# One group's layer-norm statistics a tile later, and the last tile's transposes in another bank

## The chip, the cores and the metric

The kernel runs on one core of one Trainium2 chip. The metric is the device time of one execution in microseconds. Three runs of the kernel before gave 315.44, 316.03 and 316.64 us, median 316.03.

## The reference

The input x has 16 sequences of 256 tokens of 128 features, 4096 tokens in all. Each token is layer-normalised to xn. From xn two things are computed and multiplied:

```python
xn = _layernorm(x, axis=-1)                 # mean and variance over 128 features
s = _L0_attn_ref(xn, ...)                   # two complex linear recurrences along the sequence, then sigmoid(h @ W_gate + b_gate) * h
g = _silu(_L0_ffn_ref(xn, ...))             # top-2 of 8 experts per token
x = x + s * g
```

In the expert part, `logits = xn @ Wg + bg`, the two largest are kept, their softmax weights scale the token's row, and each chosen expert computes `(silu(r @ W1) * (r @ W3)) @ W2` with a hidden size of 512. All matrix products are done in about float32 precision, as sums of products of a high and a low part.

## The kernel before

The tokens are worked in four groups q = 0 to 3 of 1024 (eight columns of 128 tokens). For each group, VectorE (DVE) takes `bn_stats` of the eight columns (`statistics`, line 797), joins them (`means`, `variance`: eight `bn_aggr` and one addition that writes `var_eps`), GpSimd (POOL) raises that to the power -0.5 (`inverse_deviation`, line 520, tile `rstd`), DVE forms minus mean times deviation (`shift_of_mean`, line 812, tile `nmr`), and ScalarE (ACT) writes the normalised columns (`normed`, line 630, two halves of four). TensorE (PE) then transposes them (`tokens`), multiplies by the router's weights (`logits`) and by the recurrence's (`project`, tile `u`), mixes along the sequence by a matrix (`mix`, tile h), transposes h (`turn`), and forms the gate (`gate`, `back`).

The routed rows, scaled by their weights on ACT (`weighted_rows`, line 667), are scattered by POOL to regions of DRAM sorted by expert (line 542). They come back as 71 tiles of 128 rows: 34 worked one at a time, 15 pairs, and 7 at the end. The hidden layer of a tile t goes: load the rows (SyncE's queue, SP), transpose them on PE, split them into a high part (ACT) and a low part (DVE, `row_lo`, line 1128), multiply by W1 and W3 (PE, `up`, lines 1429 to 1431), silu (ACT), product (DVE, `multiplied`, line 1134), transpose (PE, `transpose_hidden`, line 1461), split again (ACT line 748, DVE line 1144), multiply by W2 (PE, `down`, lines 1485 and 1486), reduce (DVE, line 1153), scatter to DRAM (POOL, line 551). PE works tile j's `up` and then tile j-1's transposes and tile j-2's `down`.

The groups 2 and 3 are not prepared ahead. Their work is hung between the tiles by tables keyed by tile: `STATS_AT` says at which tile the statistics of a group begin (four columns in that tile, four in the next, means and variance in the one after), `NORM_AT` from which tile ACT normalises it, and `STEPS` after which tile PE does which step. Every engine has its own instruction list in a fixed order. On DVE, the work of tile t comes in this order: what follows the step of the tile before (`after_step`), `spread(t)` (the statistics), `multiplied`, then four `small_step`s with two small instructions each, between which `row_lo` of the next tile, the low hidden part of the tile before and the reduction stand. On ACT it is: `after_step`, silu, the next row's high part, the hidden high part of the tile before, and then `spread(t)` with `normed` and `weighted_rows`.

The transposed rows go to PSUM bank 4 in every tile. The transposed hidden activations of the last seven tiles go to bank 0 (`turned_bank`, line 341); PE may write there only when DVE has read the tile before's low part out of it (`hidt_lo_done`).

Of the kernel before, what the change touches and what calls it, by code (L numbers as in the profile page):

```python
# [60 lines left out]
J = len(UNITS)  # L61
# [4 lines left out]
FIRST_PAIR, WEIGHTS = OPENS[LONE], 3  # L66
# [29 lines left out]
    28: (("turn", 3),), 29: (("gate", 3),), 30: (("back", 3),),  # L96
}

STATS_AT = {2: 0, 3: 8}
NORM_AT = {2: 4, 3: 12}  # L100
ROUTE_AT = {2: 8, 3: 17}

# [22 lines left out]
def share(table, q, t):  # L125

    at, counts = table[q]
    first = (K * GT // 2 if q == 1 else 0) + sum(counts[:max(t - at, 0)])
    return range(first, first + (counts[t - at] if 0 <= t - at < len(counts) else 0))
# [6 lines left out]
def sent_down(j):  # L136

    if UNITS[j] == 1:
        return [j - 1] if j and UNITS[j - 1] == 2 else [j - 2] if j > 1 and UNITS[j - 2] == 1 else []
    return [j - 2, j - 1] if UNITS[j - 1] == 1 else [j - 1]  # L140


def build(nc, x, w_re0, b_re0, w_im0, b_im0, w_re1, b_re1, w_im1, b_im1, w_gate, b_gate,
# [11 lines left out]
    with ctx:  # L155
# [3 lines left out]
        def sem(name):  # L159
            return ctx.enter_context(nc.semaphore(name))  # L160
# [96 lines left out]
        banks = [ctx.enter_context(nc.psum_tensor(f"bank{i}", [P, 512], F32)) for i in range(8)]  # L257
# [49 lines left out]
        hidt_ready, hidt_hi_done, hidt_lo_done = sem("hidt_ready"), sem("hidt_hi_done"), sem("hidt_lo_done")  # L307
# [24 lines left out]
        def turning(j):  # L332

            n = UNITS[:j].count(2) % 2
            return banks[2 * n], banks[2 - 2 * n]
# [5 lines left out]
        def turned_bank(j):  # L341


            return banks[7] if j == FIRST_PAIR - 1 else turning(j)[1]

        def y_bank(j):

# [165 lines left out]
        def _(pool):  # L513
# [6 lines left out]
            def inverse_deviation(q):  # L520
                pool.wait_ge(var_done, q + 1)
                if q:
                    for half in range(2):
                        pool.wait_ge(xn_done[half], HT4 * q)
                pool.tensor_tensor(rstd[:], var_eps[:], half_power[:], ALU.pow).then_inc(rstd_done, 1)

            def row_ids(q, half):
                n = half * HALF
                if q:
                    half_sent(pool, q - 1, half)  # L530
                pool.iota(rows[:, n:n + HALF, D].bitcast(U32), [[1, GT // 2], [TOK, K]], base=q * GT + n // K,
                          channel_multiplier=NT).then_inc(ids_done, 1)

            def scatter_row(q, n):
                i, slot = n // K, n % K
                if n == 0:
                    pool.wait_ge(idx_done, q + 1)
                if n % HALF == 0:
                    pool.wait_ge(ids_done, 2 * q + n // HALF + 1)
                pool.wait_ge(row_done, q * ROWS + n + 1)  # L540
                at = slot * GT + i
                pool.indirect_dma_start(  # L542
                    out=rows_dram[:, :],
                    out_offset=bass.IndirectOffsetOnAxis(ap=slot_row[:, q % 2, at:at + 1], axis=0),
                    in_=rows[:, n], in_offset=None).then_inc(sent_by(q, n), 16)
# [37 lines left out]
            for q in range(2):  # L583
                if q:
                    row_ids(q, 0)
                for n in range(HALF if q else ROWS):
                    scatter_row(q, n)
            inverse_deviation(2)
            for j in range(J + 1):
                for t in range(TILE[j], TILE[j] + UNITS[j]) if j < J else ():  # L590
                    for q in ROWS_SENT:
                        for n in share(ROWS_SENT, q, t):
                            if n % HALF == 0:
                                row_ids(q, n // HALF)
                            scatter_row(q, n)
                    for q, at in STATS_AT.items():
                        if t == at + 2 and q > 2:
                            inverse_deviation(q)
                for d in sent_down(j) if j < J else (J - 2, J - 1):
                    scatter_result(d)  # L600

# [194 lines left out]
        def _(dve):  # L796
# [15 lines left out]
            def shift_of_mean(q):  # L812
                dve.wait_ge(rstd_done, q + 1)
                if q:
                    dve.wait_ge(xn_done[1], HT4 * q)
                    if q > 1:
                        dve.wait_ge(xn_done[0], HT4 * q)
                dve.scalar_tensor_tensor(out=nmr[:], in0=moments[:, q % 2, :, 0], scalar=-1.0, in1=rstd[:],
                                         op0=ALU.mult, op1=ALU.mult).then_inc(nmr_done, 1)
# [281 lines left out]
            def small_step(t, s):  # L1101

                for n in range(s * EACH, (s + 1) * EACH):
                    for q, at in ROUTE_AT.items():
                        step = (t - at) * 4 * EACH + n
                        if step >= CHOSEN:
                            step = max(step - PAUSE, CHOSEN) if step >= CHOSEN + PAUSE else ROUTE_STEPS
                        if 0 <= step < ROUTE_STEPS:
                            routing(q, step)
                    for g, at in PLAN_AT.items():  # L1110
                        if 0 <= (t - at) * 4 * EACH + n < PLAN_STEPS:
                            planning_step(g, (t - at) * 4 * EACH + n)
                    for g, at in REST_AT.items():
                        if 0 <= (t - at) * 4 * EACH + n < REST_STEPS:
                            plan_rest(g, (t - at) * 4 * EACH + n)
                if s == 3 and t + 1 in NORM_AT.values():
                    shift_of_mean(next(q for q, at in NORM_AT.items() if at == t + 1))

            def spread(t):

                for q, at in STATS_AT.items():
                    if at <= t < at + 2:
# [16 lines left out]
            def hidden_lo(j):  # L1139
                for half in range(UNITS[j]):  # L1140
                    t = TILE[j] + half
                    dve.wait_ge(hidt_hi_done, t + 1)
                    hi, lo = hidden(j, half)
                    dve.tensor_tensor(lo, (bank_of(j, half) if UNITS[j] == 2 else turned_bank(j))[:], hi.bitcast(F32),  # L1144
                                      ALU.subtract).then_inc(hidt_lo_done, 1)
# [13 lines left out]
            for j in range(J):  # L1159
                t, alone = TILE[j], j and UNITS[j - 1] == 1  # L1160
# [56 lines left out]
        def _(pe):  # L1217
# [243 lines left out]
            def transpose_hidden(j):  # L1461
                t, bank = TILE[j], turned_bank(j)
                pe.wait_ge(hid_done, t + 1)
                pe.wait_ge(hidt_lo_done, t)
                if j == FIRST_PAIR - 1:
                    pe.wait_ge(idx_done, NG)
                    pe.wait_ge(count_seen, NG + 1)
                for c in range(NC):
                    mm = pe.transpose(bank[:, c * P:(c + 1) * P], hid[:, t % 2, c * P:(c + 1) * P], ident[:])  # L1469
                mm.then_inc(hidt_ready, 1)  # L1470
# [29 lines left out]
            for j in range(J):  # L1500
                t, alone, follows = TILE[j], j and UNITS[j - 1] == 1, j + 1 < J
# [71 lines left out]
```

## Time and profile before

| | us |
|---|---|
| median of three runs | 316.03 |
| the profiled execution, its own time | 315.75 |
| its span, first to last instruction | 314.0 |
| PE busy | 289.3 (92%) |
| DVE busy | 230.4 (73%) |
| ACT busy | 171.0 (54%) |
| POOL busy | 149.1 (47%) |

The span is 1.75 us shorter than the execution's time. Times in rows count from the span's start. Of a busy engine the profile gives the time its instructions cover. Matmuls overlap and their ends are modelled, so PE's busy time says that it had work in flight and not that it ran at its peak.

### The profile page before, as it was taken

Reading aid. Unit: us, or ns where it says so; the run is one execution under the profiler, and the core shown is the slowest. Engines: PE = TensorE matmul, PEld = TensorE weight load, DVE = VectorE, ACT = ScalarE, POOL = GpSimd, SP = SyncE. Lnnn points to the kernel's source line nnn. Section 1 sums busy time; section 2 is a strip of 40 time slices with the busy share of each in tenths; the row PEclk is TensorE's granted clock in tenths of the full one; section 3 lists DMA queues with packets and bytes.
Section 4 is the critical chain, followed back from the end, with each engine's and each line's share of the span. In section 5 each row is a group of like instructions: output and inputs, shape, how many; then the busy total and the mean of one; then the engine's idle time right before and its main releaser. Section 6 shows DMA issues by size and latency. Waiting matters only on the chain.

```text
span 314.0 us, 6542 instructions
## 1 busy us (share of the span) xinstructions
PE 289.3 (92%) x1973; PEld 255.7 (81%) x1973; DVE 230.4 (73%) x614; ACT 171.0 (54%) x361; POOL 149.1 (47%) x172
## 2 busy tenths in 40 slices
PE   8885795999999999999999998999999999997983
PEld 8774754899987989889998888999999999786331
DVE  3898887998598795768776785786776777574086
ACT  2889557576255975466646654455455554442031
POOL 2448878677114666376656742234344343334010
PEclk9955599999999999999999999999999999999998
DMA  6959714036210151112419649759786834940696
GB/s 188 348 174 324 224 49 145 29 90 181 70 33 20 42 153 51 36 43 69 109 52 154 181 126 352 247 194 319 263 287 243 312 99 151 335 133 13 226 382 195
DMA packets 42797, 52.17 MB, mean 166 GB/s; under 512 B 5622, under 2 KB 33530, under 8 KB 40844
## 3 DMA queue, kind: packets, MB, share of 16 engines
q1 hardware_dynamic: 36428, 40.57, 41.8%
q0 software_dynamic: 4320, 8.43, 8.1%
q10 hardware_dynamic: 2016, 2.76, 2.5%
q8 instruction: 18, 0.29, 0.4%
q14 instruction: 15, 0.12, 0.1%
HBM read 22.20 MB, written 14.26 MB: 116 GB/s over the span
## 4 chain that ended last, share of the span: by engine, by line
PE 65%; DVE 13%; issue 6%; ACT 6%; DMA 4%; POOL 2%; SPq 1%; POOLq 0%; DVEq 0%
PE bank L1485 12%; PE bank L1429 5%; PE bank L1438 5%; PE bank L1431 5%; PE bank L1430 5%; PE bank L1469 4%; PE bank L1440 4%; PE bank L1439 4%; PE bank L1486 4%; PE bank L1220 3%; PE bank L1221 3%; PE bank L1222 3%; PE bank L1531 3%; DMA early<-in_L_attn_x 3%; PE bank L1405 2%
## 5 line engine op out<-in xcount | busy, mean ns | idle before, releaser
L551 POOL DMA_INDIRECT y_dram<-stage,row x71 | 69.5, 978 | 104.4 <-DVE stage L1153 89.9
L542 POOL DMA_INDIRECT rows_dram<-rows,slot_row x64 | 68.4, 1068 | 25.3 <-issue 15.0
L735 ACT ACTIVATE stage<-bank 128x512 f32<-128x512 f32 x71 | 42.4, 598 | 69.4 <-PE bank L1431 40.2
L1485 PE MATMUL bank<-ew,hid_t 128*128 x284 | 73.0, 340 | 1.3 <-DVE stage L1153 0.7
L1485 PEld LDWEIGHTS bank<-ew,hid_t 128*128 128x128 f32 x284 | 53.4, 188 | 1.7 <-issue 1.6
L748 ACT ACTIVATE hid_t<-bank 128x512 fp32r<-128x512 f32 x71 | 40.8, 598 | 10.6 <-PE bank L1469 7.9
L1137 DVE TENSOR_TENSOR stage<-bank,stage 128x512 f32<-128x512 f32 x41 | 28.1, 686 | 17.5 <-PE bank L1431 17.0
L1429 PE MATMUL bank<-ew,row_t_hi 128*128 x82 | 34.6, 422 | 4.7 <-DVE row_t_lo L1131 4.5
L1486 PE MATMUL bank<-ew,hid_t 128*128 x164 | 36.4, 222 | 0.0
L1137 DVE TENSOR_TENSOR bank<-bank,stage 128x512 f32<-128x512 f32 x30 | 21.0, 699 | 17.8 <-PE bank L1440 17.7
L1431 PE MATMUL bank<-ew,row_t_hi 128*128 x82 | 32.3, 394 | 0.0
L1430 PE MATMUL bank<-ew,row_t_lo 128*128 x82 | 32.2, 392 | 0.0
L1144 DVE TENSOR_TENSOR hid_t<-bank,hid_t 128x512 fp32r<-128x512 f32 x41 | 28.0, 682 | 5.1 <-ACT hid_t L748 5.1
L1486 PEld LDWEIGHTS bank<-ew,hid_t 128*128 128x128 f32 x164 | 31.4, 191 | 0.0
L1153 DVE TENSOR_REDUCE stage<-bank 128x128 f32<-128x256 f32 (+1 forms) x56 | 27.1, 485 | 1.9 <-PE bank L1486 1.9
L1486 PE MATMUL bank<-ew,xt 128*128 x120 | 26.6, 222 | 0.0
L1469 PE MATMUL bank<-ident,stage 128*128 128x128 f32 x164 | 24.6, 272 | 0.6 <-DVE hid_t L1144 0.6
L729 ACT ACTIVATE row_t_hi<-bank 128x128 fp32r<-128x128 f32 (+1 forms) x56 | 17.1, 306 | 12.8 <-PE bank L1405 12.4
L1438 PE MATMUL bank<-row_t_hi,u 128*128 128x256 f32 x80 | 23.0, 287 | 0.7 <-DVE xt L1144 0.7
L1486 PEld LDWEIGHTS bank<-ew,xt 128*128 128x128 f32 x120 | 22.9, 191 | 0.0
L1429 PEld LDWEIGHTS bank<-ew,row_t_hi 128*128 128x128 f32 x82 | 15.4, 188 | 8.9 <-issue 6.9
L1469 PEld LDWEIGHTS bank<-ident,stage 128*128 128x128 f32 x164 | 19.1, 140 | 4.2 <-issue 0.7
(178 smaller groups left out, 703.4 us busy)
## 6 DMA issues: line engine op xcount, KB each, us to landing
u<-ew SPq DMA_DIRECT2D x10, 1024.0 KB, 5.0
mix<-ew SPq DMA_DIRECT2D x5, 1024.0 KB, 5.5
stage<-in_L_ffn_W SPq DMA_DIRECT2D x15, 256.0 KB, 4.9
early<-in_L_attn_x SPq DMA_DIRECT2D x7, 512.0 KB, 4.8
row<-rows_dram SPq DMA_DIRECT2D x41, 64.5 KB, 2.0
xn_dram<-early SPq DMA_DIRECT2D x4, 512.0 KB, 4.0
u<-xn_dram SPq DMA_DIRECT2D x4, 512.0 KB
ew<-y_dram SPq DMA_DIRECT2D x8, 256.0 KB, 6.9
```

Source lines behind the costliest of these rows:

```text
L542: pool.indirect_dma_start(out=rows_dram[:, :], out_offset=bass.IndirectOffsetOnAxis(ap=slot_row[:, q % 2, at:at + 1], axis=0), in_=rows[:, ...
L551: pool.indirect_dma_start(out=y_dram[:, :], out_offset=bass.IndirectOffsetOnAxis(ap=row[:, k, D:ROW].bitcast(U32), axis=0), in_=y[:, t % Y ...
L735: act.activation(silu[:, t % 2], bank[:], ACT.Silu).then_inc(silu_done, 1)
L748: act.activation(hidden(j, half)[0], (bank_of(j, half) if UNITS[j] == 2 else turned_bank(j))[:], ACT.Copy).then_inc(hidt_hi_done, 1)
L1137: dve.tensor_tensor(to, bank[:], silu[:, t % 2], ALU.mult).then_inc(hid_done, 1)
L1429: pe.matmul(to, rt_hi[:, 0:P], hi, start=True, stop=False)
L1430: pe.matmul(to, rt_lo[:, 0:P], hi, start=False, stop=False)
L1431: pe.matmul(to, rt_hi[:, 0:P], lo, start=False, stop=True).then_inc(ready, 1)
L1438: pe.matmul(to, hi, rt_hi[:], start=True, stop=False, skip_group_check=True)
L1469: mm = pe.transpose(bank[:, c * P:(c + 1) * P], hid[:, t % 2, c * P:(c + 1) * P], ident[:])
L1485: pe.matmul(to, hi[:, at:at + P], w[c], start=(c == 0), stop=False, skip_group_check=True)
L1486: mm = pe.matmul(to[:, 0:D], lo[:, at:at + P], w[c][:, 0:D], start=False, stop=(c == NC - 1), skip_group_check=True)
```

## The change

The third group is q = 2. Its statistics begin at tile 1 in place of tile 0, so that their halves stand in tiles 1 and 2 and means and variance in tile 3. POOL's `inverse_deviation(2)` moves from ahead of the tile loop into tile 3. `shift_of_mean` of the groups 2 and 3 moves from the last small step of the tile before their `normed` (tiles 3 and 11) to the first small step of `normed`'s own tile (tiles 4 and 12). The last tile's hidden activations are transposed in bank 4, and PE no longer waits there for the low part of the tile before.

```diff
-STATS_AT = {2: 0, 3: 8}
+STATS_AT = {2: 1, 3: 8}
...
-            return banks[7] if j == FIRST_PAIR - 1 else turning(j)[1]
+            return banks[7] if j == FIRST_PAIR - 1 else banks[4] if j == J - 1 else turning(j)[1]
...
-            inverse_deviation(2)
             for j in range(J + 1):
                 for t in range(TILE[j], TILE[j] + UNITS[j]) if j < J else ():
+                    for q, at in STATS_AT.items():
+                        if t == at + 2:
+                            inverse_deviation(q)
                     for q in ROWS_SENT:
...
-                    for q, at in STATS_AT.items():
-                        if t == at + 2 and q > 2:
-                            inverse_deviation(q)
...
-                if s == 3 and t + 1 in NORM_AT.values():
-                    shift_of_mean(next(q for q, at in NORM_AT.items() if at == t + 1))
+                if s == 0 and t in NORM_AT.values():
+                    shift_of_mean(next(q for q, at in NORM_AT.items() if at == t))
...
-                pe.wait_ge(hidt_lo_done, t)
+
+                pe.wait_ge(hidt_lo_done, t if j < J - 1 else t - 1)
```

DVE's list from the end of the preparation into tile 1, before (`stage` is the hidden product, `row_t_lo` the low part of tile 1's row, `u` here the low part of the transposed h; `taken`, `used`, `base` and `hop` are small instructions of the plan of tiles):

```order
94 L854 TENSOR_TENSOR early<-bank,h_bias 128x4x128 [waits w_lo_done,h_ready]
95 L801 BN_STATS stats<-early 128x6 [waits x_in0]
96 L801 BN_STATS stats<-early 128x6 x3
97 L1137 TENSOR_TENSOR stage<-bank,stage 128x512 [waits c_ready,silu_done]
98 L1026 TENSOR_SCALAR taken<-tile_end 1x8 [waits planning,planned]
99 L1029 TENSOR_TENSOR used<-used,taken 1x8 [waits planning]
100 L1131 TENSOR_TENSOR row_t_lo<-bank,row_t_hi 128x128 [waits rt_hi_done]
```

The same place in the changed kernel, as far as the first half of the statistics (the line numbers are lower by one there):

```order
94 L853 TENSOR_TENSOR early<-bank,h_bias 128x4x128 [waits w_lo_done,h_ready]
95 L1136 TENSOR_TENSOR stage<-bank,stage 128x512 [waits c_ready,silu_done]
96 L1025 TENSOR_SCALAR taken<-tile_end 1x8 [waits planning,planned]
97 L1028 TENSOR_TENSOR used<-used,taken 1x8 [waits planning]
98 L1130 TENSOR_TENSOR row_t_lo<-bank,row_t_hi 128x128 [waits rt_hi_done]
99 L1030 TENSOR_TENSOR used<-used,taken 1x7 [waits planning]
100 L1032 TENSOR_SCALAR base<-used 1x1 [waits planning]
101 L1034 TENSOR_TENSOR hop<-used 1x7 [waits planning]
102 L1036 TENSOR_SCALAR hop<-hop 1x7 [waits planning]
103 L860 TENSOR_TENSOR u<-bank,u 128x512 [waits ht_hi_done] x2
104 L800 BN_STATS stats<-early 128x6 [waits x_in0]
105 L800 BN_STATS stats<-early 128x6 x3
```

The wait for x left its place ahead of tile 0's product and stands behind the low parts of h, in the place where the second half of the statistics stood.

DVE's list at the end of tile 3 and in tile 4, before:

```order
142 L1153 TENSOR_REDUCE stage<-bank 128x128 [waits y_ready]
143 L818 SCALAR_TENSOR_TENSOR nmr<-moments,rstd 128x8 [waits xn_done0,xn_done1,rstd_done]
144 L841 TENSOR_TENSOR u<-bank,u 128x512 [waits u_hi_done] x2
145 L1137 TENSOR_TENSOR stage<-bank,stage 128x512 [waits c_ready,silu_done]
146 L969 COPY counts<-bank 1x8 [waits count_ready]
147 L979 CAST padded<-counts 1x8 [waits planning]
148 L1131 TENSOR_TENSOR row_t_lo<-bank,row_t_hi 128x128 [waits rt_hi_done]
```

And in the changed kernel:

```order
142 L1152 TENSOR_REDUCE stage<-bank 128x128 [waits y_ready]
143 L840 TENSOR_TENSOR u<-bank,u 128x512 [waits u_hi_done] x2
144 L1136 TENSOR_TENSOR stage<-bank,stage 128x512 [waits c_ready,silu_done]
145 L968 COPY counts<-bank 1x8 [waits count_ready]
146 L978 CAST padded<-counts 1x8 [waits planning]
147 L817 SCALAR_TENSOR_TENSOR nmr<-moments,rstd 128x8 [waits xn_done0,xn_done1,rstd_done]
148 L1130 TENSOR_TENSOR row_t_lo<-bank,row_t_hi 128x128 [waits rt_hi_done]
```

`nmr` passed the low parts of u, tile 4's product and two small instructions, and stands just ahead of tile 5's row.

POOL's list around the third group's deviation, before:

```order
36 L542 DMA rows_dram<-rows,slot_row 35072x129 [waits row_done] x7
37 L525 TENSOR_TENSOR rstd<-var_eps,half_power 128x8 [waits xn_done1,xn_done0,var_done]
38 L531 IOTA rows 128x8 [waits sent0_late,sent0_1]
39 L542 DMA rows_dram<-rows,slot_row 35072x129 [waits row_done,ids_done]
40 L542 DMA rows_dram<-rows,slot_row 35072x129 [waits row_done] x3
41 L551 DMA y_dram<-stage,row 8192x128 [waits y_done]
```

And in the changed kernel:

```order
36 L542 DMA rows_dram<-rows,slot_row 35072x129 [waits row_done] x7
37 L531 IOTA rows 128x8 [waits sent0_late,sent0_1]
38 L542 DMA rows_dram<-rows,slot_row 35072x129 [waits row_done,ids_done]
39 L542 DMA rows_dram<-rows,slot_row 35072x129 [waits row_done] x3
40 L551 DMA y_dram<-stage,row 8192x128 [waits y_done]
41 L525 TENSOR_TENSOR rstd<-var_eps,half_power 128x8 [waits xn_done1,xn_done0,var_done]
```

The deviation went behind one list of row numbers, four row scatters and the first result's scatter.

## Rows read from the trace of the kernel before

**Rows 1.** The page's chain that ended last: share of the span by engine.

```profile
PE 65%; DVE 13%; issue 6%; ACT 6%; DMA 4%; POOL 2%; SPq 1%; POOLq 0%; DVEq 0%
```

**Rows 2.** Stretch 54 to 74: length, busy by engine (count), clock, DMA share.

```profile
54.00:74.00 20.00, 20.00 (x135) 17.64 (x134) 19.27 (x76) 14.68 (x32) 14.66 (x16) 1.00 0.21 59
```

**Rows 3.** PE, tiles 1, 2: start, duration, instruction, [idle before <-releaser].

```profile
53.39 0.50 PE L1429 MATMUL bank<-ew,row_t_hi 128*128 x1 [1.89 <-DVE row_t_lo L1131]
...
56.85 0.49 PE L1429 MATMUL bank<-ew,row_t_hi 128*128 x1
```

**Rows 4.** Timeline of DVE, tiles 0 to 2.

```profile
51.33 0.87 DVE L801 BATCH_NORM_STATS2 stats<-early 128x6 f32<-128x128 f32 x4 [1.47 <-DMA early<-in_L_attn_x]
52.12 0.67 DVE L1137 TENSOR_TENSOR stage<-bank,stage 128x512 f32<-128x512 f32 x1
...
52.98 0.27 DVE L1131 TENSOR_TENSOR row_t_lo<-bank,row_t_hi 128x128 fp32r<-128x128 f32 x1
...
53.80 1.27 DVE L861 TENSOR_TENSOR u<-bank,u 128x512 fp32r<-128x512 f32 x2
55.00 0.85 DVE L801 BATCH_NORM_STATS2 stats<-early 128x6 f32<-128x128 f32 x4
...
56.44 0.27 DVE L1131 TENSOR_TENSOR row_t_lo<-bank,row_t_hi 128x128 fp32r<-128x128 f32 x1
...
58.36 0.62 DVE L806 BATCH_NORM_AGGREGATE moments<-stats 128x2 f32<-128x6 f32 x8
...
59.10 0.69 DVE L1137 TENSOR_TENSOR stage<-bank,stage 128x512 f32<-128x512 f32 x1
```

**Rows 5.** Timeline of ACT, tiles 0 and 1.

```profile
50.84 2.43 ACT L674 ACTIVATE rows<-early,weight 128x128 f32<-128x128 f32 x8
53.17 1.06 ACT L652 ACTIVATE u<-bank 128x512 fp32r<-128x512 f32 x2
```

**Rows 6.** Timeline of DVE, tiles 3 to 5.

```profile
65.57 0.14 DVE L818 SCALAR_TENSOR_TENSOR nmr<-moments,rstd 128x8 f32<-128x8 f32 x1
...
67.81 0.27 DVE L1131 TENSOR_TENSOR row_t_lo<-bank,row_t_hi 128x128 fp32r<-128x128 f32 x1
...
69.79 1.27 DVE L841 TENSOR_TENSOR u<-bank,u 128x512 fp32r<-128x512 f32 x2
...
72.09 0.27 DVE L1131 TENSOR_TENSOR row_t_lo<-bank,row_t_hi 128x128 fp32r<-128x128 f32 x1
```

**Rows 7.** Timeline of PE, tile 6.

```profile
72.50 0.49 PE L1429 MATMUL bank<-ew,row_t_hi 128*128 x1
```

**Rows 8.** Timeline of ACT, tiles 4 and 5.

```profile
67.55 1.64 ACT L635 ACTIVATE early<-early,nmr,rstd 128x128 f32<-128x128 f32 x4
69.09 1.05 ACT L646 ACTIVATE u<-bank 128x512 fp32r<-128x512 f32 x2
```

**Rows 9.** Timeline of POOL, the third group's deviation.

```profile
59.27 1.67 POOL L525 TENSOR_TENSOR rstd<-var_eps,half_power 128x8 f32<-128x8 f32 x1 [1.39 <-DVE var_eps L810]
```

**Rows 10.** The page's group of POOL's row scatters: busy, mean ns, idle before.

```profile
L542 POOL DMA_INDIRECT rows_dram<-rows,slot_row x64 | 68.4, 1068 | 25.3 <-issue 15.0
```

**Rows 11.** Timeline of ACT, tile 12.

```profile
103.63 1.64 ACT L635 ACTIVATE early<-early,nmr,rstd 128x128 f32<-128x128 f32 x4
```

**Rows 12.** Timeline of DVE, tile 12.

```profile
103.98 0.28 DVE L1131 TENSOR_TENSOR row_t_lo<-bank,row_t_hi 128x128 fp32r<-128x128 f32 x1
```

**Rows 13.** Timeline of PE, tile 15.

```profile
113.32 0.49 PE L1429 MATMUL bank<-ew,row_t_hi 128*128 x1 [0.28 <-DVE row_t_lo L1131]
```

**Rows 14.** Timeline of all engines, the last two tiles.

```profile
285.02 0.63 PE L1469 MATMUL bank<-ident,stage 128*128 128x128 f32 x4 [0.63 <-DVE hid_t L1144]
...
287.15 0.38 PE L1485 MATMUL bank<-ew,hid_t 128*128 x1 [0.63 <-DVE hid_t L1144]
...
289.51 0.97 POOL L551 DMA_INDIRECT y_dram<-stage,row  x1 [0.43 <-issue]
```

**Rows 15.** Timeline of DVE, beside POOL's deviation.

```profile
59.70 0.17 DVE L1000 TENSOR_TENSOR passed<-steps,tile_end 1x32 f32<-1x32 f32 x1
```

## The prediction

> **What bounds the kernel now.** I read first the page's chain that ended last: PE holds 65% of the span, DVE 13%, ACT 6% [rows 1]. Then the stretch in which the third group is prepared, 54 to 74: PE is busy for all 20.00 us at a granted clock of 1.00 (its upper level, 2.4 GHz), and DVE for 19.27 [rows 2]. So the bound is PE, but with DVE nearly full beside it: what DVE gets late there, PE gets late, unless the step has slack. The slack is read tile by tile from the timelines. PE's first product of a tile (L1429) needs the low part of the tile's row (`row_t_lo`, L1131). Where PE visibly idles for it, in tile 1, PE starts at 53.39 and the low part started at 52.98, 0.41 earlier [rows 3, 4]. Wherever this distance is 0.41, the tile hangs on DVE: tile 2 (56.44 to 56.85) [rows 3, 4] and tile 6 (72.09 to 72.50) [rows 6, 7]. Rows without an idle time can hide this, since PE's ends are modelled.
>
> **The wait at the start.** In tile 0 DVE stands 1.47 us for x and then takes four columns' statistics, 51.33 to 52.12, or 0.79; both stand ahead of tile 0's product, and PE idles 1.89 ahead of tile 1 [rows 3, 4]. The change takes both away from there, so PE can start tile 1 earlier by up to 1.89 (x has landed by 51.3, long before tile 1 asks for it). What is late next? ACT scales eight rows from 50.84 for 2.43 us, and only then, at 53.17, makes the high parts of h [rows 5]. DVE's low parts of h follow at 53.80, without idle before them [rows 4]. PE's gate step waits for these, and nothing in that chain looks at the statistics. Behind it, from 55.00, DVE takes four columns' statistics (before: the second four, now: the first), then tile 1's product, then tile 2's low part at 56.44 [rows 4]. So PE's start of tile 2, 56.85, stays where it was: the wait splits into shorter ones ahead of the gate and of tile 2. I cost this part at 0; its ends are 0 and -1.89.
>
> **The statistics in the full stretch.** Four columns less lie in the empty time, four more in the full one. Tile 1 takes as many as before. Tile 2 takes four (0.79) and loses means and variance (58.36 to 59.10, 0.74) [rows 4], +0.05. Tile 3 takes means and variance, +0.74. From tile 3 on DVE is thus 0.79 late, and [rows 2] leave it 0.73 us of idle time in the whole stretch, in pieces.
>
> **The shift of the mean, third group.** `nmr` stood at 65.57 and takes 0.14; now it stands just ahead of tile 5's row, which began at 67.81 [rows 6]. With the 0.79 it starts at 68.6 and ends at 68.7. ACT began to normalise at 67.55 [rows 8]; queued behind that instruction on ACT are the high parts of u, tile 5's silu and tile 6's row. Now it begins at 68.75, 1.2 late. The high parts of u follow 1.54 later (67.55 to 69.09) and take about 0.53 each (1.05 for two) [rows 8]: the first is there at 70.8. DVE's low parts of u began at 69.79 [rows 6]; with its own lateness it would be ready at 70.58, so it waits for ACT until 70.85, +1.06. From there it goes without a break to tile 6's low part, 72.09 to 73.15, and PE from 72.50 to 73.55. Ends: 0.79, if only DVE's lateness counts, and 1.2, ACT's; I take +1.05, where the two meet. PE's smaller loss in tile 4 lies inside it.
>
> **POOL's deviation.** It moves behind one list, four row scatters and one result's scatter. POOL was free at 59.27 - 1.39 = 57.88 [rows 9]. A scatter with the issue ahead of it is (68.4 + 15.0) / 64 = 1.30 us [rows 10]; five end at about 64.5, and `rstd` with its 1.67 [rows 9] at 66.2. `nmr` asks at 68.6, so 2.4 us are to spare: cost 0. The row scatters come 1.4 us earlier at first, and nobody waits for them there. If that cover goes, each microsecond over it goes to ACT and PE.
>
> One rule speaks against moving this instruction. The trace first: beside `rstd` (59.27 to 60.94) DVE ran `passed` at 59.70, with two operands in SBUF, in 0.17 us [rows 9, 15], so nothing held it. The Trainium skill, "SBUF — State Buffer", section "SBUF: two separate sides", says that such a DVE instruction and a GpSimd instruction that reads SBUF exclude each other for the whole instruction. By the row the sum stays; by the rule up to 1.67 us of DVE time would be added, a rival below.
>
> **The shift of the mean, last group.** `nmr` moves from tile 11 to just ahead of tile 13's row, at 103.98 [rows 12], and ends 0.14 later [rows 6]. ACT began to normalise at 103.63 [rows 11]; now at 104.2, +0.55. ACT goes on without a break to the high parts of u in tile 14, DVE to tile 15's low part, and PE idles for exactly that (0.28, released by `row_t_lo`) at 113.32 [rows 13]. Ends: 0, if ACT catches up in between, and 0.55; I take +0.55.
>
> **The last tile.** Its transposes wait 0.63 for the low part of the tile before, at 285.02; the last product waits 0.63 again, at 287.15, for what follows from them [rows 14]. Now the transposes go at once into bank 4, which nothing reads any more, and the product of the tile before takes their place at 285.02. ACT's and DVE's parts of the last tile move with the transposes, so does the last product, and there is room ahead of it (0.63 and the transposes' own 0.63). Ends: -0.63 and -1.26, as far as that room goes; since the next matmul starts before a modelled end, I take a little over the first, -0.75. POOL's last scatter (289.51) [rows 14] follows the last reduction, and the tail's loads follow it.
>
> **The sum.** 0 + 1.05 + 0 + 0.55 - 0.75 = +0.85, so 315.75 becomes 316.6. The profiled execution is 0.28 below the three runs' median of 316.03; against that it is 316.9. I predict 316.8, nearer the median, since that is of three runs and the profile of one.
>
> **The rivals.**
> First, the start's gain stays: PE keeps its 1.89 because the low parts of h come earlier than I think or because tile 2 has slack, and the later costs are swallowed by it. For it speaks that the largest single idle time of DVE there goes. Against it, ACT's 2.43 and the 0.41 in tile 2 [rows 3 to 5]. -1.89 - 0.75: 313.4. Chance 0.08.
> Second, the losses do not reach PE: the two `nmr` and the statistics are late only beside PE's work. For it speaks that PE shows no idle ahead of tile 6 [rows 7]; against it, the 0.41. Only -0.75 is left: 315.3. Chance 0.20.
> Third, the end's gain does not come, because the scatter and the tail's loads go at their own pace whatever the last product does: 316.03 + 1.6 = 317.6. Chance 0.13.
> Fourth, slower by a new wait: `rstd` is late, because the result's scatter ahead of it on POOL waits for tile 0's reduction. It decides from 2.4 us of lateness; 2 us beyond it would put +2 on ACT and PE: 318.9. Chance 0.06.
> Fifth, the exclusion at the port holds: one DVE instruction of tile 3 or 4 stands up to 1.67, 318.5. The skill's sentence is the one above. The row speaks against it. Chance 0.03.
> My forecast has 0.50.
>
> **Range and chances.** About 0.5%, 1.6 us, is what a measurement of this kernel can tell from no change, so faster means under 314.45 and slower over 317.6. Faster: the first rival and a little, 0.09. Slower: half of the third, the fourth, the fifth and the upper end of my own, 0.16. Same: 0.75. The range from 314.7 to 318.0 leaves out the first rival below and the fourth and fifth above with a little of the others, some 0.2. My own case's range is 316.0 to 317.5.
>
> **What would show it.** The statistics stand behind the low parts of h, with no wait for x; tile 1 starts before 52.5 on PE, and tile 2 at 56.8 as before, with PE idle ahead of the gate and of tile 2. Tile 6 starts near 73.5, and ACT idles about 1 us for `nmr` ahead of the normalising in tile 4. Tile 15 is about 1.6 later than 113.32. The last transposes come about 0.75 sooner, measured from the product before them, and PE does not idle for DVE ahead of them. I am wrong if tile 2 starts over half a microsecond sooner, if tile 6 starts less than 0.5 later, or if `rstd` ends after DVE asks for it.

## The result, and the profile after

The changed kernel took 317.05 us (median of 22 runs, 316.27 to 319.04), the kernel before 315.99 (22 runs, 315.43 to 317.95). The ratio is 1.0036 with a 95% interval of 1.0022 to 1.0051: about 1.1 us slower, between 0.7 and 1.6. The forecast was 316.8.

The profiled execution took 317.1 us, span 315.4. Since the preparation ahead of the tiles takes a varying time from one execution to the next (below), I count from T0, the start of tile 0's first product on PE: 48.86 before, 49.36 after.

The table has one row for each kernel of this document; the experiments from end_only on are described below. Its stretches run between the starts of the tiles' first products in PE's timeline of one profiled execution, in us; "last" is the start of the last tile's product (L1485). The last two columns are of the timed runs: the ratio is taken over all runs of both kernels, so it need not be the quotient of the two medians.

| kernel | T0 | T0 to tile 2 | tile 2 to 6 | 6 to 15 | 15 to last | T0 to span's end | median | ratio to before [95%] |
|---|---|---|---|---|---|---|---|---|
| before | 48.86 | 7.99 | 15.65 | 40.82 | 173.83 | 265.14 | 315.97 to 316.06 | 1 |
| after | 49.36 | 7.97 | 16.86 | 41.27 | 172.95 | 266.04 | 317.05 | 1.0036 [1.0022, 1.0051] |
| end_only | 48.95 | 7.98 | 15.55 | 40.85 | 172.99 | 264.45 | 315.15 | 0.9978 [0.9954, 1.0003] |
| shift_back | 48.23 | 8.81 | 17.56 | 40.84 | 173.11 | 267.07 | 316.23 | 1.0001 [0.9982, 1.0021] |
| shift3_back | 48.58 | 7.99 | 16.80 | 40.83 | 173.16 | 267.72 | 316.25 | 1.0006 [0.9994, 1.0019] |
| stats_in_gap | 48.10 | 7.82 | 15.67 | 40.84 | 172.86 | 264.30 | 314.41 | 0.9954 [0.9937, 0.9971] |
| rows_later | 47.87 | 6.50 | 17.83 | 41.29 | 172.96 | 265.83 | 315.69 | 0.9988 [0.9965, 1.0012] |
| dev_ahead | 47.90 | 8.55 | 16.81 | 41.28 | 172.81 | 266.50 | 316.89 | 1.0028 [1.0001, 1.0054] |
| dev_shift_back | 47.85 | 8.81 | 16.16 | 40.81 | 173.15 | 265.85 | 315.99 | 0.9990 [0.9966, 1.0015] |
| gap_rows | 48.18 | 7.29 | 15.76 | 40.84 | 172.98 | 263.92 | 313.84 | 0.9933 [0.9910, 0.9957] |
| low_zero | 48.86 | 8.49 | 15.56 | 40.83 | 173.61 | 265.54 | 316.04 | 0.9981 [0.9953, 1.0010] |

The last product thus moves by -0.02 + 1.21 + 0.45 - 0.88 = +0.76 us against T0, the end of the span by +0.90.

The page's chain that ended last, against [rows 1]: PE gives up four points to DVE and ACT.

```profile
PE 61%; DVE 15%; ACT 8%; issue 7%; DMA 4%; POOL 2%; SPq 1%; POOLq 0%; DVEq 0%
```

The stretch 54 to 74 (columns as in [rows 2]):

```profile
54.00:74.00 20.00, 18.43 (x124) 15.89 (x122) 18.78 (x74) 13.54 (x30) 15.21 (x16) 1.00 0.21 60
```

PE is no longer busy throughout: 1.57 us are idle. PE's timeline, tiles 1, 2, 6 and 15, against [rows 3, 7, 13]:

```profile
52.56 0.49 PE L1428 MATMUL bank<-ew,row_t_hi 128*128 x1 [0.57 <-DVE row_t_lo L1130]
...
55.11 0.47 PE L1219 MATMUL bank<-u,gate_hi 128*128 128x512 f32 x1 [0.35 <-DVE u L860]
...
57.33 0.49 PE L1428 MATMUL bank<-ew,row_t_hi 128*128 x1 [0.59 <-DVE row_t_lo L1130]
...
74.19 0.50 PE L1428 MATMUL bank<-ew,row_t_hi 128*128 x1 [0.74 <-DVE row_t_lo L1130]
...
115.46 0.50 PE L1428 MATMUL bank<-ew,row_t_hi 128*128 x1 [0.73 <-DVE row_t_lo L1130]
```

The one idle time of 1.89 has become three, 0.57, 0.35 and 0.59, and tile 2 starts no sooner after T0. Tiles 6 and 15, which had 0 and 0.28 of idle time, have 0.74 and 0.73. DVE's timeline, against [rows 4, 6]:

```profile
51.12 0.69 DVE L1136 TENSOR_TENSOR stage<-bank,stage 128x512 f32<-128x512 f32 x1 [0.89 <-PE bank L1430]
...
54.28 1.29 DVE L860 TENSOR_TENSOR u<-bank,u 128x512 fp32r<-128x512 f32 x2 [0.98 <-ACT u L651]
55.48 0.86 DVE L800 BATCH_NORM_STATS2 stats<-early 128x6 f32<-128x128 f32 x4
...
63.65 0.62 DVE L805 BATCH_NORM_AGGREGATE moments<-stats 128x2 f32<-128x6 f32 x8
...
65.18 0.15 DVE L1028 TENSOR_TENSOR used<-used,taken 1x8 f32<-1x8 f32 x1
...
66.90 1.26 DVE L840 TENSOR_TENSOR u<-bank,u 128x512 fp32r<-128x512 f32 x2
...
69.11 0.17 DVE L817 SCALAR_TENSOR_TENSOR nmr<-moments,rstd 128x8 f32<-128x8 f32 x1
...
71.48 1.29 DVE L840 TENSOR_TENSOR u<-bank,u 128x512 fp32r<-128x512 f32 x2 [0.28 <-ACT u L645]
...
73.79 0.27 DVE L1130 TENSOR_TENSOR row_t_lo<-bank,row_t_hi 128x128 fp32r<-128x128 f32 x1
...
105.67 0.16 DVE L817 SCALAR_TENSOR_TENSOR nmr<-moments,rstd 128x8 f32<-128x8 f32 x1
```

The wait for x is gone from tile 0, but DVE now stands 0.98 for ACT ahead of h's low parts. And `nmr` waits for nothing; ACT waits for `nmr`, as its timeline shows against [rows 5, 8, 11]:

```profile
51.33 2.44 ACT L673 ACTIVATE rows<-early,weight 128x128 f32<-128x128 f32 x8
53.66 1.06 ACT L651 ACTIVATE u<-bank 128x512 fp32r<-128x512 f32 x2
...
69.31 1.65 ACT L634 ACTIVATE early<-early,nmr,rstd 128x128 f32<-128x128 f32 x4 [0.81 <-DVE nmr L817]
...
105.87 1.65 ACT L634 ACTIVATE early<-early,nmr,rstd 128x128 f32<-128x128 f32 x4 [0.44 <-DVE nmr L817]
```

POOL's deviation, against [rows 9], ends at 66.68, 2.43 before `nmr` starts:

```profile
64.92 1.76 POOL L525 TENSOR_TENSOR rstd<-var_eps,half_power 128x8 f32<-128x8 f32 x1
```

The end, timeline of all engines, against [rows 14]: the last transposes go without a wait, and the 0.63 ahead of the last product are 0.20.

```profile
286.30 0.62 PE L1469 MATMUL bank<-ident,stage 128*128 128x128 f32 x4
...
287.09 0.38 PE L1485 MATMUL bank<-ew,hid_t 128*128 x1 [0.17 <-DVE hid_t L1143]
...
288.41 0.38 PE L1485 MATMUL bank<-ew,hid_t 128*128 x1 [0.20 <-DVE hid_t L1143]
...
290.78 0.97 POOL L551 DMA_INDIRECT y_dram<-stage,row  x1 [0.36 <-issue]
```

### The profile page after: what moved, and what is told of

It reads as the page before. It is cut to its first block, busy times and chain, and to the rows that moved or that the text cites. A ratio compares the mean times of both kernels' runs of the same rounds, so it can differ in the third digit from the quotient of the medians.

```text
span 315.4 us, 6542 instructions
## 1 busy us (share of the span) xinstructions
PE 289.0 (92%) x1973; PEld 255.0 (81%) x1973; DVE 230.9 (73%) x614; ACT 170.5 (54%) x361; POOL 149.6 (47%) x172
## 4 chain that ended last, share of the span: by engine, by line
PE 61%; DVE 15%; ACT 8%; issue 7%; DMA 4%; POOL 2%; SPq 1%; POOLq 0%; DVEq 0%
PE bank L1485 11%; PE bank L1437 5%; PE bank L1428 5%; PE bank L1439 4%; PE bank L1438 4%; PE bank L1486 4%; PE bank L1430 4%; PE bank L1429 4%; PE bank L1469 3%; ACT rows L673 3%; PE bank L1219 3%; PE bank L1531 3%; DMA early<-in_L_attn_x 3%; PE bank L1221 3%; PE bank L1220 3%
## 5 line engine op out<-in xcount | busy, mean ns | idle before, releaser
L1485 PE MATMUL bank<-ew,hid_t 128*128 x284 | 73.0, 340 | 1.1 <-DVE stage L1152 0.7
L1485 PEld LDWEIGHTS bank<-ew,hid_t 128*128 128x128 f32 x284 | 53.4, 188 | 1.7 <-issue 1.6
L1437 PE MATMUL bank<-row_t_hi,u 128*128 128x256 f32 x80 | 23.0, 287 | 0.7 <-DVE xt L1143 0.7
L1439 PE MATMUL bank<-row_t_hi,u 128*128 128x256 f32 x80 | 22.2, 278 | 0.0
```

Source lines behind the costliest of these rows:

```text
L1437: pe.matmul(to, hi, rt_hi[:], start=True, stop=False, skip_group_check=True)
L1439: mm = pe.matmul(to, lo, rt_hi[:], start=False, stop=True, skip_group_check=True)
L1485: pe.matmul(to, hi[:, at:at + P], w[c], start=(c == 0), stop=False, skip_group_check=True)
```

## The experiments

The theory was the sum of the prediction: the start gives nothing since ACT's eight rows hold tile 2; the later statistics and above all the later `nmr` cost about 1 us at tile 6 and half a microsecond at tile 15; the last tile gives 0.75 back. The rivals: only DVE's lateness counts at tile 6; the move on POOL costs something; the end gives nothing.

**The end alone** (the kernel before with the change's two edits for the last tile):

```diff
-            return banks[7] if j == FIRST_PAIR - 1 else turning(j)[1]
+            return banks[7] if j == FIRST_PAIR - 1 else banks[4] if j == J - 1 else turning(j)[1]
-                pe.wait_ge(hidt_lo_done, t)
+                pe.wait_ge(hidt_lo_done, t if j < J - 1 else t - 1)
```

> The kernel before with only the last tile's part (bank 4, no wait for the tile before). My theory: nothing differs up to the last two tiles; PE's last transposes come about 0.8 us sooner than before, measured from tile 0's first product (before: 285.02 - 48.86 = 236.16), so does the last product (before: 238.29), and the tail passes it on whole: about 315.2 against 316.0. Rival, the tail goes at its own pace: the last product is sooner, but the span from tile 0 on stays at 265.1 and the time at 316.0.

Measured: 315.15, 0.9 under the kernel before, with an interval that just reaches 1. In the trace the stretch from tile 15 to the last product is 0.84 shorter. Timeline of its end:

```profile
284.20 0.62 PE L1469 MATMUL bank<-ident,stage 128*128 128x128 f32 x4
...
286.32 0.38 PE L1485 MATMUL bank<-ew,hid_t 128*128 x1 [0.20 <-DVE hid_t L1144]
...
288.69 0.97 POOL L551 DMA_INDIRECT y_dram<-stage,row  x1 [0.36 <-issue]
```

POOL's last scatter starts 2.37 after the last product, as in the changed kernel: the tail follows. From T0 the last product is 0.92 sooner (237.37 against 238.29) and the span's end 0.69. The third rival falls as far as one trace and 12 runs say.

**Both shifts back** (the changed kernel, `nmr` again at the end of tiles 3 and 11):

```diff
-                if s == 0 and t in NORM_AT.values():
-                    shift_of_mean(next(q for q, at in NORM_AT.items() if at == t))
+                if s == 3 and t + 1 in NORM_AT.values():
+                    shift_of_mean(next(q for q, at in NORM_AT.items() if at == t + 1))
```

> The changed kernel with the shift of the mean of both groups back at the end of the tile before. My theory: two separate costs in the changed kernel, the eight statistics in DVE's full stretch (0.8 in tile 6) and the late shift of the mean, through ACT (0.4 more in tile 6, 0.45 in tile 15). So here tile 6 starts 0.8 later than before, measured from tile 0 (before 23.64, changed 24.83, here 24.45), tile 15 also 0.8 later (before 64.46, changed 66.10, here 65.3), and with the end's gain the time is that of before, 316.0. Rival, the statistics alone cost it: tile 6 at 24.8 and tile 15 at 66.1 as in the changed kernel, 317.0.

Measured: 316.23. Tile 15 came back (40.84), but tile 2 to 6 took 17.56, more than in the changed kernel: here the theory missed. Timeline of DVE, and then of POOL:

```profile
67.45 0.17 DVE L817 SCALAR_TENSOR_TENSOR nmr<-moments,rstd 128x8 f32<-128x8 f32 x1 [1.03 <-POOL rstd L525]
```

```profile
44.03 4.35 POOL L542 DMA_INDIRECT rows_dram<-rows,slot_row  x1 [0.30 <-issue]
...
65.69 1.73 POOL L525 TENSOR_TENSOR rstd<-var_eps,half_power 128x8 f32<-128x8 f32 x1
```

With the deviation behind five scatters and `nmr` in its old place, DVE waits 1.03 us for POOL in this execution. So the wait of the prediction's fourth rival exists. Whether it comes in every execution is open. In the trace of the changed kernel, DVE starts the low parts of u, ahead of which `nmr` used to stand, at 66.90; POOL's deviation ended at 66.68, so the old place would have asked just in time there. Here a scatter of 4.35 us held POOL up, and which scatter is held differs from execution to execution (last section). Six of this kernel's 12 runs took 315.29 to 315.85 and six 316.61 to 317.23; the profiled one took 317.07 and is of the longer six. The trace is of one execution, so what the shorter six waited for is not shown. The median is 0.8 under the changed kernel's, although this trace is 1.03 longer from T0 to the span's end. What the runs do show is that the two moves belong together: the later place of `nmr` leaves POOL 2.4 us to spare, and this kernel gave that up.

**Only the last group's shift back:**

```diff
+                if s == 0 and t == NORM_AT[2]:
+                    shift_of_mean(2)
+                if s == 3 and t + 1 == NORM_AT[3]:
+                    shift_of_mean(3)
```

> The changed kernel with only the last group's shift of the mean back at the end of tile 11. My theory: tile 6 as in the changed kernel (24.8 from tile 0), tile 15 with the same lateness as tile 6 and no more (64.46 + 1.2 = 65.65 from tile 0, changed 66.10), the time 0.45 under the changed kernel's. Rival, tile 15 loses its time for another reason (what the third group's lateness left behind): 66.1 from tile 0, time as the changed kernel's.

Measured: 316.25, and 40.83 from tile 6 to 15, as before the change. PE, tile 15, waits the 0.28 of [rows 13] again:

```profile
114.20 0.49 PE L1430 MATMUL bank<-ew,row_t_hi 128*128 x1 [0.28 <-DVE row_t_lo L1132]
```

The 0.45 at tile 15 is thus `nmr`'s place alone. The medians differ by 0.80, more than the 0.45 that was expected. (The profiled execution, 318.04, was the longest of this kernel's 13 runs and ended 2 us late behind the last product, 28.94 us against 26.85 before.)

**The deviation ahead of the loop again:**

```diff
+            inverse_deviation(2)
             for j in range(J + 1):
...
-                        if t == at + 2:
+                        if t == at + 2 and q > 2:
```

> The changed kernel with POOL's third deviation ahead of the tile loop, as before the change. My theory: POOL stands idle some 5 us for the variance, which tile 3 makes, so the second half of the group's row scatters comes later (the last one at about 81 against 77.9), but tile 9's row is fetched in time all the same (PE transposes it at 87.9 in the changed kernel); tile 2 to tile 6 takes 16.8 as in the changed kernel, and the time is the changed kernel's, 317.0. Rival, the deviation's own tile was needed: tile 9 starts later against tile 6 (15.38 in the changed kernel, 17 or more here) and the time is 318.5 or more.

Measured: 316.89, and in every stretch behind tile 2 the changed kernel's figures (16.81, 41.28). POOL stood idle 4.82 us for it:

```profile
63.63 1.67 POOL L525 TENSOR_TENSOR rstd<-var_eps,half_power 128x8 f32<-128x8 f32 x1 [4.82 <-DVE var_eps L810]
```

So beside the later `nmr` POOL's move costs and brings nothing by itself. Beside the old place of `nmr` it is not free, as shift_back showed.

**The deviation ahead and both shifts back** (the edits of dev_ahead and of shift_back together; left of the change are the statistics a tile later and the last tile):

> The changed kernel with the third deviation ahead of the loop and the shift of the mean of both groups back at the end of the tile before: only the place of the statistics and the last tile differ from before. My theory: POOL has the deviation before DVE asks for it at the end of tile 3, so the wait of 1.03 us for it that the kernel with the shift back alone showed is gone, and what stays is DVE's backlog: tile 2 to tile 6 takes 16.45 (before 15.65, changed 16.86), tile 6 to tile 15 takes 40.82 as before. With the end's 0.8 the time is that of before, 316.0. Rival, the deviation was not what the shift waited for: 17.5 from tile 2 to tile 6.

Measured: 315.99, 0.9 less than dev_ahead, from which it differs by the place of `nmr` alone; in the traces 0.65 at tile 6 and 0.47 at tile 15. Against shift_back, from which it differs by the deviation's place alone and in whose trace a scatter is held at the same point (last section), the stretch from tile 2 to 6 is 1.40 shorter. What the later statistics cost alone is 16.16 - 15.65 = 0.51, with PE waiting for DVE at tile 6:

```profile
72.82 0.49 PE L1429 MATMUL bank<-ew,row_t_hi 128*128 x1 [0.33 <-DVE row_t_lo L1131]
```

That is less than the 0.79 that DVE is late; the rest, I take it, went into idle time that DVE had.

**The statistics in DVE's empty time** (the kernel before with the last tile's edits, and all eight columns of the third group ahead of h's low parts in tile 1; means and the rest where they were):

```diff
+                if t == STATS_AT[2] + 1:
+                    statistics(2, 0, GT)
...
-                    if at <= t < at + 2:
+                    if q > 2 and at <= t < at + 2:
```

> The kernel before with the last tile's part, and with all eight columns' statistics of the third group ahead of the low parts of h in tile 1, where DVE waits for ACT in the changed kernel; means, variance, deviation and shift of the mean stand where they did before. My theory: DVE has 0.98 to 1.5 us of idle time there, the eight take 1.57, so the low parts of h are late by 0.1 at most and tile 1's product follows them directly: tile 2 starts 0.7 sooner than before, measured from tile 0 (before 7.99, here 7.3), and keeps it to tile 6 (23.64, here 22.9); with the end's 0.8 the time is 314.5. Rival, tile 2 is held by PE's gate step or by ACT and not by the statistics in DVE's list: 8.0 from tile 0 and 315.2.

Measured: 314.41. Timeline of DVE, then of ACT:

```profile
51.64 1.62 DVE L801 BATCH_NORM_STATS2 stats<-early 128x6 f32<-128x128 f32 x8
53.60 1.29 DVE L861 TENSOR_TENSOR u<-bank,u 128x512 fp32r<-128x512 f32 x2 [0.34 <-ACT u L652]
```

```profile
50.63 2.46 ACT L674 ACTIVATE rows<-early,weight 128x128 f32<-128x128 f32 x8 [0.45 <-DMA rows_dram<-rows,slot_row]
```

All 1.62 us of statistics fit ahead of the wait for ACT and cost nothing that this trace shows; 0.34 us of the wait are left over, less than the 0.45 by which ACT's rows were themselves late for POOL's scatter. Here the theory missed: tile 2 was to come 7.3 after T0 and came at 7.82, a gain of 0.17 and not of 0.7, since ACT's rows still stand ahead of h. The stretch 2 to 6 is the kernel before's (15.67). Against end_only the trace shows 0.15 from T0 to the span's end; the medians differ by 0.74, and how much of that is chance in six runs stays open.

**ACT's rows later** (the changed kernel; four rows in tile 1 and four in tile 2, in place of eight in tile 0):

```diff
-ROWS_MADE = {1: (0, (8,)), ...
+ROWS_MADE = {1: (1, (4, 4)), ...
```

> The changed kernel with ACT's eight scaled rows of tile 0 moved to tiles 1 and 2, four in each. My theory: these rows hold the high parts of h and by that tile 2, so now the start's gain comes through: tile 2 starts 1.2 to 1.6 us sooner than in the changed kernel measured from tile 0 (7.97 there, 6.4 to 6.8 here). Tile 6 still starts 16.8 after tile 2, since the backlog of DVE and the late shift of the mean are as they were. Time 315.6 against the changed kernel's 317.05. Rival, tile 2 is held by PE's own steps or by the statistics' place on DVE: 7.97 from tile 0 and the time of the changed kernel.

Measured: 315.69. Tile 2 starts 6.50 after T0, 1.47 sooner than in the changed kernel: ACT's eight rows were what held it. (The profiled execution of dev_ahead, with the rows in their old place and nearly the same T0 of 47.90, has 8.55.) But tile 2 to 6 took 17.83 and not the expected 16.8. Timeline of DVE:

```profile
67.12 0.17 DVE L817 SCALAR_TENSOR_TENSOR nmr<-moments,rstd 128x8 f32<-128x8 f32 x1 [1.04 <-POOL rstd L525]
```

DVE is 1.5 us sooner and POOL is not. POOL's scatters follow each other without a break here and do not go by T0: `rstd` starts at 65.37 in this execution and at 64.92 in the changed kernel's, while T0 is 47.87 and 49.36. So the deviation is late even for the later `nmr`, and in this pair of traces two thirds of the gain go there: tile 6 is only 0.50 sooner (24.33 after T0 against 24.83). The medians differ by more, 1.36; part of the trace's loss may belong to its early T0.

**Both** (stats_in_gap with the line of rows_later):

> The kernel with all eight columns' statistics in DVE's gap of tile 1 and the last tile's part, and besides ACT's eight scaled rows of tile 0 moved to tiles 1 and 2, four in each. My theory: ACT no longer holds the low parts of h, DVE's statistics do (0.34 us of idle time go), and a late row scatter on POOL no longer reaches tile 2: tile 2 starts 0.35 sooner from tile 0 than without the rows' move (7.82 there, 7.45 here), and the time is 314.1 against 314.4. Rival, the rows in tiles 1 and 2 delay the gate's tanh and silu on ACT, and tile 3 or 4 gives back what tile 2 gained: 314.4 or more.

Measured: 313.84, ratio 0.9933 [0.9910, 0.9957], better than both kernels. Timeline of DVE, then of PE:

```profile
51.63 1.63 DVE L801 BATCH_NORM_STATS2 stats<-early 128x6 f32<-128x128 f32 x8
53.19 1.26 DVE L861 TENSOR_TENSOR u<-bank,u 128x512 fp32r<-128x512 f32 x2
```

```profile
54.00 0.48 PE L1222 MATMUL bank<-u,gate_hi 128*128 128x512 f32 x1 [0.58 <-DVE u L861]
```

Now the statistics do stand ahead of h's low parts, but with ACT out of the way tile 2 is still at 7.29, and the deviation is ahead of the scatters, so `nmr` finds it in time (2 to 6: 15.76).

**What holds POOL's long scatter** (the kernel before, with zeros in place of the subtraction):

```diff
-                dve.tensor_tensor(ew[:, e * EC:(e + 1) * EC, 1], ew_raw[PLACE[e]]..., ALU.subtract
-                                  ).then_inc(w_lo_done, 1)
+                dve.memset(ew[:, e * EC:(e + 1) * EC, 1].bitcast(F32), 0.0).then_inc(w_lo_done, 1)
```

> The kernel before, in which DVE writes zeros as the low parts of the expert weights and does not read two SBUF operands for them (left out: the low parts of the weights). Asked: what holds POOL's row scatter between 44 and 49 us for 3.06 to 4.35 us where the others take 0.96. Theory: DVE's subtraction for those low parts (128x1536, 1.74 us each, two SBUF operands); in every trace so far the long scatter ends 0.83 to 0.88 us after the last of these subtractions, and the 2.01 us scatter at 31.11 us ends 0.84 us after the one at 30.52. Then, without the subtraction, no row scatter from 30 to 50 us takes over 1.1 us except the one at 38.5 us that stands beside the cast, and POOL's scatters come 2 to 3 us sooner behind it; tile 2 stays at 7.9 to 8.1 us after tile 0, since ACT's rows hold it, and the time stays within 1 us of the kernel before. Rival: the transfers at that time hold it (the DMA share rises from 0.12 to over 0.8 between 44 and 50 us); then a scatter there still takes 3 us or more.

Measured: no scatter from 28 to 50 us over 1.03 us but the one beside the cast (1.45), and the time unchanged. Timeline of POOL, and of DVE:

```profile
44.77 0.96 POOL L542 DMA_INDIRECT rows_dram<-rows,slot_row  x1 [0.31 <-issue]
46.03 0.96 POOL L542 DMA_INDIRECT rows_dram<-rows,slot_row  x1 [0.30 <-issue]
```

```profile
45.22 1.34 DVE L823 MEMSET ew<- 128x1536 f32 x1 [0.26 <-issue]
46.83 1.34 DVE L823 MEMSET ew<- 128x1536 f32 x1 [0.27 <-issue]
...
51.84 0.87 DVE L801 BATCH_NORM_STATS2 stats<-early 128x6 f32<-128x128 f32 x4 [1.95 <-DMA early<-in_L_attn_x]
```

The transfers of that time are there (DMA share 0.45 from 46 to 48, 0.31 in the kernel before), the long scatter is not: it was the subtraction. The kernel before agrees: its scatter at 49.35, behind the subtractions, took 0.96 while the share was 0.81 from 48 to 50. One expectation missed: tile 2 came 8.49 after T0, not 7.9 to 8.1. DVE waited 1.95 for x where it waited 1.47, so all behind it was later. That more of POOL's scatters now run beside x's load is the likely reason; no run shows it.

## Why the prediction was right

- **The start, 0.** Right, and by its own steps: no wait for x, tile 1 sooner (3.20 after T0 against 4.53), tile 2 where it was (7.97 against 7.99). rows_later shows that ACT's rows are the cover: without them 1.47 come out. The first rival, a gain that stays, falls. The wait that the change removes is itself not fixed: end_only, with the same start as before, shows PE idle for 1.06 instead of 1.89 ahead of tile 1, and tile 2 still at 7.98. That the two figures of tile 2 agree to 0.02 is luck, though: with the same start as the changed kernel, shift3_back has 7.99, dev_ahead 8.55, and shift_back and dev_shift_back 8.81. In these last three ACT's rows wait 0.47 to 0.72 for a scatter of POOL to land (last section), and the prediction had no term for that.
- **Third group, +1.05.** Right in mechanism, 0.16 too small: 1.21. ACT began to normalise 1.26 later after T0 (1.2 foretold) and waited 0.81 for `nmr`, and DVE 0.28 for ACT ahead of u's low parts, as foretold. It is made of about 0.5 of statistics (dev_shift_back) and 0.65 of `nmr`'s place (against dev_ahead). The second rival, losses that do not reach PE, falls: PE idles 0.74 at tile 6 where it showed none. The distance of 0.41 between the low part's start and PE's was the sign, and it is 0.40 again (73.79 to 74.19).
- **POOL, 0.** Right: the 2.4 us to spare were 2.43. One figure beside it was not: the row scatters come 3.0 us earlier at first (their list at 58.40 - 49.36 = 9.04 after T0, before 60.93 - 48.86 = 12.07) and not 1.4, since `rstd`'s own 1.67 goes from ahead of them too; nothing hung on it. The cost is not zero everywhere, either; shift_back and rows_later turn it into 1.03 and 1.04.
- **The port.** Beside `rstd` (64.92 to 66.68) DVE ran `used` at 65.18, two operands in SBUF, in 0.15 us, and was not held; the fifth rival fell, at this place. The exclusion of which the Trainium skill tells in "SBUF — State Buffer", section "SBUF: two separate sides", did show elsewhere (below), in the direction that the prediction had not looked at: POOL waits there, not DVE.
- **Last group, +0.55.** Right in mechanism, 0.10 too large: 0.45, from `nmr` alone (shift3_back).
- **Last tile, -0.75.** Right in mechanism, 0.13 too small: -0.88 in the trace, -0.84 in end_only, whose median is 0.9 lower.
- **The sum.** +0.85 foretold; +0.76 at the last product, +0.90 at the span's end, +1.06 between the medians (0.7 to 1.6). Adding it to the profiled execution and then choosing 316.8 left 0.25 to the median. The errors of the terms (-0.02, +0.16, -0.10, -0.13) are of both signs and leave -0.09; that the sum came so near is in part luck. The medians alone give the same steps: the end -0.91 (end_only against the kernel before), the statistics +0.84 (dev_shift_back against end_only), `nmr`'s places +0.90 (dev_ahead against dev_shift_back), the deviation's place +0.16 (the changed kernel against dev_ahead). Each is coarse, since the intervals of these kernels reach about 0.8 us to either side.

The change put its statistics behind the low parts of h, where DVE is full, while DVE stood idle 0.98 ahead of them. stats_in_gap put all eight columns into that idle time, and no cost of theirs shows in its trace.

## What to carry to other kernels

An idle time that one instruction ends is worth only what the next wait leaves; look for what stands on the other engines ahead of the same step (here ACT's 2.4 us), and move that with it. An instruction of 0.15 us, moved past 2.2 us of work (`nmr` in the third group, from 65.57 to just ahead of 67.81), costs what the engine that waits for it loses, not 0.15. When two moves on two engines answer to each other, as `rstd` and `nmr` do, undo them together. And one trace is one execution: a start that was not changed can still differ by 0.8 us at tile 2, so hold a difference between two traces against the timed medians.

## What the runs showed of the hardware

**A scatter's issue on POOL is held while DVE subtracts two SBUF operands.** In the changed kernel's timelines of POOL and DVE:

```profile
31.29 2.00 POOL L542 DMA_INDIRECT rows_dram<-rows,slot_row  x1 [0.31 <-issue]
...
46.28 3.27 POOL L542 DMA_INDIRECT rows_dram<-rows,slot_row  x1 [0.77 <-issue]
```

```profile
30.70 1.76 DVE L822 TENSOR_TENSOR ew<-stage,ew 128x1536 fp32r<-128x1536 f32 x1 [0.55 <-ACT ew L618]
...
45.25 1.74 DVE L822 TENSOR_TENSOR ew<-early,ew 128x1536 fp32r<-128x1536 f32 x1
46.92 1.74 DVE L822 TENSOR_TENSOR ew<-gated,ew 128x1536 fp32r<-128x1536 f32 x1
```

A scatter that takes 0.96 alone ends 0.83 (33.29 - 32.46) and 0.89 (49.55 - 48.66) after the subtraction, and it does not get in between the two. In low_zero the memset of 1.34 does not hold it. The Trainium skill says in "SBUF — State Buffer", section "SBUF: two separate sides", that a DVE instruction with two SBUF inputs and a GpSimd instruction that reads SBUF exclude each other, and that the one that starts first keeps the ports for its whole length. The traces agree with the first half if a scatter's issue is such an instruction (its row numbers, `slot_row`, lie in SBUF): 2.00 and 3.27 us in place of 0.96. They do not agree with the second half as the profile gives the starts: in shift_back the scatter starts at 44.03, 0.10 ahead of the subtraction at 44.13, and takes 4.35 all the same. What within the scatter's issue is held no run here shows.

It matters here because it is not always the same scatter. In six traces it is the last one of the first group's list, which starts at 43.98 to 44.39 and takes 3.85 to 4.35 (shift_back, stats_in_gap, rows_later, dev_ahead, dev_shift_back, gap_rows; T0 47.85 to 48.23). In four it is the next one, at 45.98 to 46.28, with 2.67 to 3.27 (before, after, end_only, shift3_back; T0 48.58 to 49.36). In the first case ACT's rows wait for its landing where they stand in tile 0. The timeline of ACT in shift_back:

```profile
51.02 2.45 ACT L673 ACTIVATE rows<-early,weight 128x128 f32<-128x128 f32 x8 [0.71 <-DMA rows_dram<-rows,slot_row]
```

They start 0.8 later after T0 than in the changed kernel, and tile 2 stands at 8.81.

**T0 is earlier where the clock rises earlier.** The granted clock of TensorE in two stretches of the preparation (columns as in [rows 2]), in the kernel before and in dev_ahead:

```profile
36.00:38.00 2.00, 2.00 (x11) 2.00 (x11) 1.46 (x8) 1.48 (x2) 1.70 (x2) 0.50 0.53 178
38.00:40.00 2.00, 2.00 (x16) 2.00 (x15) 1.86 (x3) 1.80 (x7) 1.68 (x2) 0.79 0.12 37
```

```profile
36.00:38.00 2.00, 2.00 (x16) 2.00 (x15) 1.50 (x7) 1.45 (x2) 1.70 (x2) 0.82 0.44 152
38.00:40.00 2.00, 2.00 (x18) 1.71 (x16) 1.98 (x4) 1.81 (x7) 1.66 (x2) 1.00 0.12 37
```

PE had been busy 0.2 to 0.4 of 2 us at 32 to 34 in the three kernels, and works without a break from 34, at 0.50 (1.2 GHz) until the clock rises to 1.00 (2.4 GHz): in dev_ahead within 36 to 38, before within 38 to 40, after at 40 (0.51 in 38 to 40). DVE's `position`, which takes PE's result there, starts at 39.77 without a wait in dev_ahead, at 40.64 after a wait of 0.77 for PE before, and at 41.25 after a wait of 1.20 after. T0 is 47.90, 48.86 and 49.36. The first of the two subtractions above starts 4.0 to 4.1 after `position` in each of these traces (43.76, 44.75, 45.25), while POOL's scatter of the first group starts at 44.15, 44.08 and 44.38; so an early rise brings the subtraction in time to hold that scatter. The order is not perfect: end_only's clock rises a little sooner than the kernel before's, and its T0 is 48.95. What sets the moment of the rise no run here tells. T0 makes up 0.50 of the 1.35 us between the two profiled executions, and the change has no part in that: all that it moves stands behind T0.
